# Two mixtures of experts: the last expert's rows spread to their tokens by gate products on TensorE, the other rows fetched meanwhile

## The diff under test

Turns of experts 0 to 6 still go through `back`. Expert 7's do not: its rows stay in `y`, and four matmuls (one per block of 128 tokens) multiply them by a matrix that holds, for each row of the turn, the gate of the token that it belongs to. DVE builds that matrix in one instruction from the tokens' places and gates, which are stored to memory and loaded back to all partitions, and adds the four products to `acc`. A turn's product is made inside the next turn of expert 7, the last one after the loop. The indirect fetches are issued during expert 7's fresh turn; a choice of expert 7 fetches a row of zeros behind the others. The down bias is added while `y` is taken, from a copy on all partitions. SyncE's queue fetches the rows of the second turn ahead of the weights of expert 1, which it now issues only when the sorted rows are in `sent`. L1's further turns use banks 4 and 5 instead of 0 to 3.

```diff
-        self.b2 = core.sb(ctx, f"{name}_b2", [EXPERTS, D])
+        self.keep = up_rows is None
+        self.b2 = core.sb(ctx, f"{name}_b2", [P, EXPERTS if self.keep else PAIR, D])
...
+    def load_biases(self, sp):
+        if self.keep:
+            sp.dma_start(self.b2[:, :, :], bcast(self.down_b)).then_inc(self.c_in[0], 16)
+    def bias(self, e):
+        return self.b2[:, e if self.keep else e % PAIR, :]
+    def bias_in(self, e):
+        return (self.c_in[0], 16) if self.keep else (self.c_in[e % PAIR], (e // PAIR + 1) * 16)
...
+        if not self.keep:
+            sp.dma_start(self.b2[:, e % PAIR, :], bcast(self.down_b[e])).then_inc(self.c_in[e % PAIR], 16)
...
+    FINAL = E - 1
+    ZERO = TILES * P
+    final_rows = nc.dram_tensor(f"{name}_final", (P, 2 * TT), F32, kind="Internal").ap()
...
+        final_wide = xn[:, 0:2, :].rearrange("p t n -> p (t n)")
+        places, gates = (final_wide.rearrange("r (p a t) -> r a t p", a=2, t=TT)[:, a, :, :] for a in range(2))
+        hots = onehot[:, :, :]
...
-        ur_ps, ht_ps = ps[:, 0:2, :], ps[:, 2:4, :]
-        t_ready, xt_ready, l_ready, steps, exp_ready, gate_ready, gt_ready, gt_copied, picked_ready, taken_ready, c_ready, \
+        ur_ps = ht_ps = ps[:, 4:6, :]
...
-                weights.load_bias(sp)
+                weights.load_biases(sp)
+                sp.dma_start(wanted[:, :], chosen.w["final_wide" if gated else "final_narrow"]).then_inc(wanted_in, 16)
+                sp.wait_ge(rows_sent, SENT)
+                sp.dma_start(xr[:, :], sent[P:2 * P, :]).then_inc(x_in, 16)
                 weights.load_up(sp, 1)
                 weights.load_down(sp, 1)
-                sp.wait_ge(rows_sent, SENT)
-                sp.dma_start(xr[:, :], sent[P:2 * P, :]).then_inc(x_in, 16)
+                sp.wait_ge(final_made, 1)
+                sp.dma_start(final_rows, final[:, :, :].rearrange("p a t -> p (a t)")).then_inc(final_out, 16)
+                sp.wait_ge(final_out, 16)
+                sp.wait_ge(x_ready, 1)
+                sp.dma_start(final_wide, bcast(final_rows.rearrange("p n -> (p n)"))).then_inc(final_in, 16)
...
+                def spread(t, q):
+                    pe.wait_ge(y_ready, t)
+                    pe.wait_ge(final_hot, q)
+                    for r in range(TT):
+                        nc.tensor.matmul(a_ps[:, r, :], hot[:, r * P:(r + 1) * P], y[:, :], start=True, stop=True).then_inc(final_sum[r], 1)
...
                         if g == 1 and not first:
                             pe.wait_ge(y_ready, t)
+                            if e == FINAL and not fresh:
+                                spread(t, q - 1)
...
+                    if e == FINAL:
+                        spread(t, q - 1)
...
-                pe.wait_ge(gate_ready, 1)
-                for r in range(TT):
-                    last = nc.tensor.transpose(gt_ps[:, r * P:(r + 1) * P], chosen.gate[:, r, :], core.ident[:, :])
-                last.then_inc(gt_ready, 1)
-                pe.wait_ge(c_in, 16)
-                pe.wait_ge(gt_copied, 1)
-                for r in range(TT):
-                    nc.tensor.matmul(a_ps[:, r, :], chosen.gate_t[:, r * P:(r + 1) * P], b2[:, :], start=True, stop=True
-                                     ).then_inc(bias_ready, 1)
+                    t, q = turns(pe, lambda e, t, row: fresh_turn(e, t), lambda e, t, n, row, q: more_turn(e, t, n, q))
+                spread(t, q)
...
+                step(V.tensor_scalar(place[:, :, :, FINAL], picked[:, 1:3, :, FINAL], float(ZERO), None, ALU.mult))
...
-                def take(t):
+                def take(t, e):
                     dve.wait_ge(down_ready, t)
                     dve.wait_ge(y_out, t * 16)
-                    V.tensor_copy(y[:, :], y_ps).then_inc(y_ready, 1)
-
-                def gated_turn(e, t, fresh):
+                    dve.wait_ge(*weights.bias_in(e))
+                    V.tensor_tensor(y[:, :], y_ps, weights.bias(e), ALU.add).then_inc(y_ready, 1)
+                def first_hot():
+                    dve.wait_ge(final_in, 16)
+                    dve.wait_ge(wanted_in, 16)
+                    V.scalar_tensor_tensor(hots, places, wanted[:, 0:1], gates,
+                                           ALU.is_equal, ALU.mult).then_inc(final_hot, 1)
+                    dve.sem_inc(wanted_ready, 1)
+                def next_hot(q):
+                    dve.wait_ge(wanted_ready, q - 1)
+                    V.scalar_tensor_tensor(hots, places, wanted[:, 1:2], gates,
+                                           ALU.is_equal, ALU.mult).then_inc(final_hot, 1)
+                    dve.wait_ge(final_hot, q)
+                    V.tensor_scalar(wanted[:, 1:2], wanted[:, 1:2], float(MORE), None, ALU.add).then_inc(wanted_ready, 1)
+                def add_final(q):
+                    for r in range(TT):
+                        dve.wait_ge(final_sum[r], q)
+                        V.tensor_tensor(acc[:, r, :], acc[:, r, :], a_ps[:, r, :], ALU.add).then_inc(bias_added, 1)
+                def add_rows():
+                    for r in range(TT):
+                        dve.wait_ge(back_in[r], KEPT * 16)
+                        for k in range(KEPT):
+                            if k:
+                                dve.wait_ge(sum_ready, KEPT * r + k)
+                            V.scalar_tensor_tensor(acc[:, r, :], yg[:, k, r, :], chosen.share[:, k, r:r + 1], acc[:, r, :],
+                                                   ALU.mult, ALU.add).then_inc(sum_ready, 1)
...
-                def more_turn(e, t, n):
+                            take(t, e - 1 if fresh else e)
+                        if g == NG - 1 and e == FINAL:
+                            if fresh:
+                                first_hot()
+                            else:
+                                add_final(q - 1)
+                                dve.sem_inc(y_out, 16)
+                                next_hot(q)
...
+                    if e == FINAL:
+                        add_final(q - 1)
+                        dve.sem_inc(y_out, 16)
+                        next_hot(q)
...
-                    V.tensor_copy(y[:, 0:D // 2], y_ps[:, 0:D // 2]).then_inc(y_ready, 1)
+                    for half in range(2):
+                        rows, columns = slice(half * S, (half + 1) * S), slice(half * (D // 2), (half + 1) * (D // 2))
+                        to = y[0:S, columns] if e == FINAL else y[rows, 0:D // 2]
+                        V.tensor_tensor(to, y_ps[rows, 0:D // 2], weights.bias(e)[rows, columns], ALU.add
+                                        ).then_inc(half_taken if half == 0 else y_ready, 1)
+                def fresh_turn(e, t):
+                    if e == FINAL:
+                        first_hot()
+                        dve.wait_ge(half_ready, 2 * TT)
+                        add_rows()
+                    take(t + 1, e)
 
                 if gated:
-                    t = turns(dve, lambda e, t, row: gated_turn(e, t, True), lambda e, t, n, row: gated_turn(e, t, False))
-                    take(t)
+                    t, q = turns(dve, lambda e, t, row: gated_turn(e, t, True), lambda e, t, n, row, q: gated_turn(e, t, False, q))
+                    take(t, FINAL)
+                    add_rows()
                 else:
-                    turns(dve, lambda e, t, row: take(t + 1), lambda e, t, n, row: more_turn(e, t, n))
+                    t, q = turns(dve, lambda e, t, row: fresh_turn(e, t), lambda e, t, n, row, q: more_turn(e, t, n, q))
+                dve.wait_ge(sum_ready, KEPT * TT)
+                add_final(q)
                 for r in range(TT):
-                    dve.wait_ge(bias_ready, r + 1)
-                    V.tensor_tensor(acc[:, r, :], acc[:, r, :], a_ps[:, r, :], ALU.add).then_inc(bias_added, 1)
-                dve.wait_ge(bias_added, TT)
-                for r in range(TT):
-                    dve.wait_ge(back_in[r], KEPT * 16)
-                    for k in range(KEPT):
-                        if k:
-                            dve.wait_ge(sum_ready, KEPT * r + k)
-                        V.scalar_tensor_tensor(acc[:, r, :], yg[:, k, r, :], chosen.share[:, k, r:r + 1], acc[:, r, :],
-                                               ALU.mult, ALU.add).then_inc(sum_ready, 1)
                     if shared:
-                        dve.wait_ge(sum_ready, KEPT * (r + 1))
+                        dve.wait_ge(bias_added, TT * (q - 1) + (r + 1))
...
+                def rows_back(t):
+                    act.wait_ge(y_out, t * 16 + 16)
+                    act.sem_inc(all_out, 1)
...
-                        if g == 0 and not first:
+                        if g == 0 and not first and (fresh or e != FINAL):
                             store(t, t - 1)
+                        if g == NG - 1 and fresh and e == FINAL:
+                            rows_back(t)
...
+                        if g == 1 and e == FINAL:
+                            rows_back(t)
```

(104 more changed lines are left out.)

14 lines of the change are left out of this document (5 added, 9 removed).

## What the kernel has to compute

```python
TOP_K = 2; E = 8
# mixture L0: I = 512
scores = softmax(flat @ router_weight.T + router_bias)
w = zeros(T, E); w[token, topk_idx] = topk_vals
gu = einsum('th,ehf->tef', flat, gate_up_proj) + gate_up_bias
gate = minimum(gu[..., :I], 7.0); up = clip(gu[..., I:], -7.0, 7.0)
act = (up + 1.0) * gate * sigmoid(gate * 1.702)
out = einsum('teh,te->th', einsum('tei,eih->teh', act, down_proj) + down_bias, w)
# mixture L1: H = 2048
combine = one_hot(topk_idx) weighted by topk_w / topk_w.sum()
out = 0.5 * gelu(flat @ shared_W + shared_b)
for e in range(E):
    out = out + combine[:, e:e+1] * (gelu(flat @ W1[e] + b1[e]) @ W2[e] + b2[e])
out = layernorm(out) * gamma + beta
x = x + out
```

## Baseline

| | us |
|---|---|
| time, median of 3 runs | 1850.14 (1845.87 to 1855.38) |
| the profiled execution's own time | 1860.83 |
| its span | 1859.0 |
| TensorE busy | 1700.3 (91%), mean granted clock 0.941 |
| VectorE busy | 980.1 (53%) |
| ScalarE busy | 582.2 (31%) |
| GpSimd busy | 341.0 (18%) |
| DMA | 246.79 MB, mean 133 GB/s |

### Profiler output for the unedited kernel

One profiled execution on the slowest core, in us unless ns is written; L12 is line 12 of the kernel. 1 busy time (PEld: TensorE's weight loads), 2 busy tenths in 40 slices (PEclk: granted clock), 3 DMA queues, 4 the chain that ended last, 5 costly groups with the idle time before them and its releaser, 6 DMA issues. The chain is left out here.

```text
span 1859.0 us, 23102 instructions
## 1 busy us (share of the span) xinstructions
PE 1700.3 (91%) x8822; PEld 1310.5 (70%) x8822; DVE 980.1 (53%) x1498; ACT 582.2 (31%) x1056; POOL 341.0 (18%) x294
## 2 busy tenths in 40 slices
PE   7899999999998989958999988989799897999994
PEld 4899999999985777733555656568587574666662
DVE  1669677686665434446999995463525320000004
ACT  4354444533522111112454422044335420111110
POOL 0430433133300010022455441100100010000002
PEclk9899999999998899977999988989898988999997
DMA  4331233122204547545346150520200093696832
GB/s 128 106 107 54 63 97 107 54 84 77 93 29 176 195 166 259 198 152 195 111 164 221 58 205 0 191 98 1 93 0 1 17 372 128 228 335 218 320 127 82
DMA packets 111204, 246.79 MB, mean 133 GB/s; under 512 B 14024, under 2 KB 43737, under 8 KB 106473
## 3 DMA queue, kind: packets, MB, share of 16 engines
q1 hardware_dynamic: 101952, 225.17, 35.0%
q10 hardware_dynamic: 6568, 11.54, 1.8%
q0 software_dynamic: 2560, 8.39, 1.4%
HBM read 225.68 MB, written 19.40 MB: 132 GB/s over the span
## 5 line engine op out<-in xcount | busy, mean ns | idle before, releaser
L374 PE MATMUL x_s_ps<-x_cxt,x_qs 128*128 128x400 f32 (+1 forms) x1152 | 245.8, 359 | 9.5 <-POOL x_qs L347 5.4
L1095 PEld LDWEIGHTS e_ps<-e_xg,e_w 128*128 128x128 f32 x1792 | 207.0, 192 | 34.5 <-issue 34.0
L400 PE MATMUL x_o_ps<-x_cx,x_pt 128*128 128x386 f32 (+1 forms) x1248 | 230.3, 343 | 0.0
L400 PEld LDWEIGHTS x_o_ps<-x_cx,x_pt 128*128 128x128 f32 (+1 forms) x1248 | 220.6, 190 | 1.4
L1095 PE MATMUL e_ps<-e_xg,e_w 128*128 128x128 f32 x1792 | 209.7, 276 | 8.3 <-issue 7.5
L374 PEld LDWEIGHTS x_s_ps<-x_cxt,x_qs 128*128 128x128 f32 x1152 | 206.9, 192 | 10.7 <-issue 10.6
L1087 PE MATMUL e_ps<-e_w,xt 128*128 128x512 f32 x352 | 162.1, 602 | 0.8 <-ACT xt L1432 0.5
L2127 PE MATMUL x_s_ps<-x_cxt,x_qs 128*128 128x512 f32 (+1 forms) x384 | 143.3, 530 | 7.8 <-POOL x_qs L2323 5.8
L1315 DVE COPY e_y<-e_ps 128x512 f32<-128x512 f32 x20 | 13.7, 687 | 240.1 <-PE e_ps L1087 240.1
L2127 PEld LDWEIGHTS x_s_ps<-x_cxt,x_qs 128*128 128x128 f32 x384 | 68.7, 196 | 86.1 <-issue 80.2
L450 DVE TENSOR_TENSOR x_pt<-x_t_ps,x_pt 128x512 fp32r<-128x512 f32 (+1 forms) x128 | 74.7, 586 | 92.6 <-ACT x_pt L540 92.2
(11 more groups left out here) (385 smaller groups left out, 2683.6 us busy)
## 6 DMA issues: line engine op xcount, KB each, us to landing
e_w<-in_L_ffn_W SPq DMA_DIRECT2D x16, 4096.0 KB, 18.1
x_cxt<-in_ctxT SPq DMA_DIRECT2D x8, 2401.5 KB, 9.3
x_cx<-in_ctx SPq DMA_DIRECT2D x8, 2304.0 KB
e_w<-in_L_ffn_gate_up_proj SPq DMA_DIRECT2D x8, 2048.0 KB, 8.2
x_stage<-in_ctxT SPq DMA_DIRECT2D x16, 768.0 KB, 4.4
x_stage<-in_ctx SPq DMA_DIRECT2D x16, 768.0 KB, 6.2
e_w<-in_L_ffn_down_proj SPq DMA_DIRECT2D x8, 1024.0 KB, 9.3
ff_w<-in_L_xattn_W SPq DMA_DIRECT2D x2, 4096.0 KB, 17.1
```

The lines of the kernel that those rows point to most:

```text
L374: last = nc.tensor.matmul(s_ps[:, n, 0:b - a], qs[:, u % 2, p, c, :], cxt[:, q, c, a:b], start=(m + c == 0), stop=(m + c == len(PARTS) + C ...
L400: last = nc.tensor.matmul(o_ps[:, 0:WIDE], pt[0:rows, p, t, :], cx[0:rows, q, t, :], start=(t + m == 0), stop=(t + m == KT - 1 + len(PARTS ...
L1095: last = nc.tensor.matmul(u_ps[:, g % 2, a * PER + n, :], w1[:, e % PAIR, m, a * hidden + c * P:a * hidden + (c + 1) * P], xg[:, m, :], st ...
```

## Measured

The edit saved 0.95% of the run time.

The changed kernel takes 1837.04 us (median of 11 runs, 1824.44 to 1845.62); the kernel before took 1855.38 us (median of 11 runs, 1844.49 to 1866.67) beside it. The ratio is 0.9905, 95% interval 0.9879 to 0.9931. That is 17.6 us less, by the interval between 12.8 and 22.4; the two medians are 18.3 us apart. (The 1850.14 us given with the kernel before is the median of three of its 11 runs.) The profiled executions have spans of 1859.0 and 1833.7 us, 25.3 us apart.

A forecast was written before the change was run, and what follows sets the result against it. TensorE, busy nearly all the time between each mixture's row fetch and closing round trip, was taken as the bound. Gains 9.9 + 5.0 + 7.8 = 22.7, less about 1, gave 21.7 us: 1829 us, range 1821 to 1839.

The forecast's parts named there:

- 9.9 us gained, no loss from later weights: Start of second mixture: rows of the second turn, fetched first, arrive before wanted, 9.9 us gained; later weights cost nothing.
- Queued behind 8 MB of weights: Start of second mixture: TensorE stands still 9.91 us because the rows' fetch is queued behind 8 MB of expert 1's weights.
- Gain 8.4 us: End of first mixture: 18.0 us become 9.6 us, with the gathers hidden under expert 7's second turn.
- gain 11.4: End of second mixture, from y to the last normalisation: 23.4 us become about 12.0 us.
- 3.44 us: First mixture, inside expert 7's second turn: the product's four matmuls add 3.44 us, all on TensorE's path.
- 3.6 us: Second mixture, last turn: product, four sums and next one-hot push the down product back by an estimated 3.6 us.
- The 1 us for added routing work and loads: Taken off the summed gains: about 1 us for the added routing operations and loads.

The follow-up runs named there:

- spreading alone: The changed kernel with the old order of loads, weights of expert 1 before the fetch of the second turn's rows: 1843.22 us, ratio 0.9951 to the kernel before.

## Looking back

### Why the prediction was right, and which of its steps missed

The forecast was 1829 us, 21.7 us less, within 1821 to 1839. The kernel takes 1837.04 us against 1855.38, ratio 0.9905 (0.9879 to 0.9931). Of the 8 us by which the time is off, 5 are the kernel before, which was taken at 1850.14 us for the forecast. The saving is 18.3 us by the medians and 21.4 us in the two mixtures of the profiles, one execution each. **Main cause: two waits for transfers were taken off the path.** One is the fetch of the second turn's rows in the second mixture, for which TensorE stood still for 9.91 us; moving only this fetch ahead of the weights of expert 1 shortened the second mixture by 12.8 us. The other, at each mixture's end, is the last store with the indirect fetches behind it; keeping expert 7's rows on chip, with the old order of loads, shortened each mixture by 5.9 us.

*The fetch: "9.9 us gained, no loss from later weights". The first half was too small, the second half wrong.* With the order of loads alone the kernel takes 1842.67 us against 1852.44, ratio 0.9932 (0.9902 to 0.9963); the second mixture goes from 376.68 to 363.91 us, the first stays (186.19 and 186.50). In the changed kernel the stretch up to expert 0's first result gains 12.7 us, not 9.9. Most of the excess is TensorE's clock, which was granted at the lower level after the wait. The kernel before, by windows (us; PE, PEld, DVE, ACT and POOL busy; granted TensorE clock; DMA share; GB/s):

```profile
1537.00:1542.00 5.00, 1.83 (x17) 1.64 (x15) 0.00 (x0) 1.14 (x4) 0.00 (x0) 1.00 1.04 384
1542.00:1547.00 5.00, 0.00 (x0) 0.00 (x0) 0.00 (x0) 0.00 (x0) 0.00 (x0) 0.54 0.57 213
1547.00:1552.00 5.00, 3.25 (x7) 1.92 (x8) 0.00 (x0) 0.59 (x1) 0.00 (x0) 0.50 0.03 9
```

After the standstill the granted clock is 0.50, which is the 1.2 GHz level; the 16 passes that follow take 8.33 us where the same 16 take 6.87 elsewhere, and four transposes 1.12 instead of 0.60. That is 2.0 us beside the 9.9. The Trainium skill, TensorE: Matmul & The Clock Gate, Part 1, says that the throttled state is the default and that activity releases it. The trace agrees: the granted clock is 1.00 ahead of the idle stretch and 0.50 behind it.

The other 0.7 us lies ahead of the wait, and the length of the wait was itself shortened by a delay ahead of it. Against the kernel with only the order of loads changed, the first down product of the kernel before started 1.8 us late (42.3 and 40.5 us after the mixture's start), which shortened its wait; why it was late is open. With the old order of loads in the changed kernel the same product was on time and TensorE waited 12.45 us for the fetch, not 9.91. The changed kernel starts that product 1.1 us later than the kernel with only the order of loads changed, so that 0.7 of the 1.8 us remain as gain.

The later weights were not free. Expert 1 never waits for them, as was argued, but expert 0's next fetch meets them: in the changed kernel it lands 5.6 us after its issue (at most 3.1 us before: issued at 1562.53, used at 1565.63); TensorE waits 2.44 us, and its 64 down passes then take 8.30 instead of 7.13 us. That turn lasts 19.9 us, not 16.3. The loss comes where the fetch is issued while the load still runs. In the changed kernel the traffic stays near 390 GB/s for 3 us more, up to about 1543; with the order of loads alone also for about 3 us (issued at 1546.29, to about 1549), and the turn lost 0.9 us; in the kernel whose indirect fetches start late it was issued at 1537.32, under 1 us ahead of the load's end, and nothing was lost. The first two differ because the fetch landed after 5.6 and 4.6 us, and because the granted clock fell to 0.57 after the longer wait (2.44 us) and stayed at 1.00 after the shorter (1.37 us). Why the one fetch took 1 us longer is open.

"Queued behind 8 MB of weights" was about half of the mechanism. With the weights early and the fetch on GpSimd's queue, the fetch landed in 7.5 us, not 16.5, but with no weights on their way it took 2.7 us. And the scatter that it waits for landed 10.8 us after its last issue beside the weights, against 3.4 in the changed kernel; TensorE still waited 3.05 us. The transfers share the engines as well as a queue. The Trainium skill, DMA: Bandwidth & Descriptors, Issuing engines are not separate DMA queues, says that transfers started by different engines run on the same 16 DMA engines and interleave. The trace agrees with the sharing: the fetch on a queue of its own was still 4.8 us slower than without the load.

*The ends: right, mechanism and size.* "Gain 8.4 us" in the first mixture measured 8.9 (19.72 to 10.77), "gain 11.4" in the second measured 11.7 (23.38 to 11.70). With the indirect fetches issued only after the last `y`, and everything else changed, the ends took 20.05 and 24.87 us and the kernel 1855.24 us, ratio 1.0017 (0.9984 to 1.005). The last store and the bias product are gone in that kernel too, so their absence does not make the gain while the fetches come late. What the store alone costs was not measured.

*The product inside the turn: too large for the first mixture, too small for the second.* "3.44 us" there measured 2.9. "3.6 us" in the last turn of the second measured 4.3. Building the next matrix takes DVE 1.14 us there, behind the four sums, and TensorE waits 1.43 us for DVE ahead of its down passes, where it waited 0.43 us before.

*The 1 us for added routing work and loads* was there, though in part as a wait. Up to the first take (DVE reading expert 0's first bank) the first mixture lost 0.2 us. The second took 63.2 us, against 62.0 with the order of loads alone, and 0.95 us of that is the wait for expert 0's own down weights. With the spreading alone the second mixture lost only 0.4 us and had no such wait; what delays these weights was not tried.

That the whole came out near the forecast is partly luck. The wait was worth 2.8 us more than forecast (the routing work already taken off), and 4.9 us of cost were missing: 3.6 from the next fetch, 0.6 in the turns between (two of their fetches are waited for, 0.43 and 0.17 us), 0.7 in the last turn. With the small surpluses at the ends, these nearly cancel.

### What to carry to other kernels

Where a stage ends with store, wait and indirect fetch, let the last batch stay on chip and go to its rows by a one-hot product, and fetch all the others during it: the extra products cost 2.9 and 4.3 us inside a turn here, the hidden round trip was worth 8.9 and 11.7. A small fetch that TensorE waits for goes ahead of a bulk load, but ask at once which small fetch the moved bulk load meets next. Price a wait of TensorE at more than its length: here 9.9 us of standing still cost 12.

### What the runs showed that was not expected

- The code between the mixtures, the same in all kernels, took from 645.07 to 666.58 us in six profiles: a spread of 21.5 us, more than either part of the change is worth. Single spans say nothing of a 1% change; stretches cut at the same instruction agree to about 0.3 us where nothing was changed (first mixture 186.19 and 186.50, or 180.34 and 180.31 us).
- The eight indirect transfers of the second mixture's rows had landed 1.8 and 3.4 us after the end of their last issue where the weights of expert 1 were held back (order of loads alone, changed kernel), and 9.9, 10.8 and 12.2 us after it where they were loading (kernel before, fetch on its own queue, spreading alone).
- DVE's one-hot instruction (is_equal, then multiply) over 128x512 takes 1.14 us, where scalar_tensor_tensor sums of the same size take about 0.75. Its inputs are read with a stride of 8 elements; whether that is the reason was not tried.
